# Two heads per step in attention's first pass: row tiles of 64, the causal triangle added by PE, both plain maxima in one operation

**Profile.** One profiled execution on the slowest core, in us unless ns is written; L12 is line 12 of the kernel. 1 busy time (PEld: TensorE's weight loads), 2 busy tenths in 40 slices (PEclk: granted clock), 3 DMA queues, 4 the chain that ended last, 5 costly groups with the idle time before them and its releaser, 6 DMA issues. The chain is left out here.

```text
span 2236.0 us, 36911 instructions
## 1 busy us (share of the span) xinstructions
PE 1888.7 (84%) x13023; PEld 1023.2 (46%) x13023; DVE 1532.1 (69%) x3868; ACT 1043.1 (47%) x1949; POOL 510.6 (23%) x568
## 2 busy tenths in 40 slices
PE   0998847999999999999899688887429788999997
PEld 0565512233333333333333255554329555888864
DVE  7986567888888888888878744477105697344456
ACT  3554414566666666666566534354103354323210
POOL 1432220000000000001410000100550687566620
PEclk9999959999999999999999888999659899999999
DMA  3476551030303021212500172000420522555555
GB/s 94 137 239 222 189 142 30 1 140 8 127 21 117 31 101 47 88 60 73 192 34 11 52 242 90 20 1 1 151 85 4 199 96 88 175 184 187 184 203 206
DMA packets 154471, 238.85 MB, mean 107 GB/s; under 512 B 18067, under 2 KB 123539, under 8 KB 152627
## 3 DMA queue, kind: packets, MB, share of 16 engines
q1 hardware_dynamic: 124434, 158.75, 22.0%
q0 software_dynamic: 21408, 69.36, 8.4%
q10 hardware_dynamic: 8448, 8.39, 1.1%
HBM read 116.23 MB, written 119.82 MB: 106 GB/s over the span
## 5 line engine op out<-in xcount | busy, mean ns | idle before, releaser
L1010 ACT ACTIVATE c_prob<-c_pst 128x512 f32<-128x512 f32 (+1 forms) x1152 | 599.6, 574 | 381.7 <-PE c_pst L968 243.4
L1108 DVE TENSOR_REDUCE c_mx<-c_pf 128x1 f32<-128x512 f32 x768 | 507.6, 684 | 92.4 <-PE c_pf L951 92.3
L951 PE MATMUL c_pf<-c_ka,c_qa 97*128 97x512 bf16 (+3 forms) x1280 | 438.6, 361 | 79.2 <-DVE c_mx L1108 38.2
L968 PE MATMUL c_pst<-c_qa,c_ka 100*128 100x512 bf16 (+3 forms) x1280 | 429.5, 353 | 17.3 <-DMA c_qa<-c_mT 13.7
L951 PEld LDWEIGHTS c_pf<-c_ka,c_qa 97*128 97x128 bf16 x1280 | 121.4, 98 | 403.1 <-DVE c_mx L1108 218.6
L984 PE MATMUL c_po<-c_prob,c_vh 128*32 128x512 f32 (+3 forms) x2560 | 297.1, 546 | 0.0
L1105 DVE CUSTOM_DVE_ANT_0 c_spare<-c_pf,c_cut 128x384 f32<-128x384 f32 (+3 forms) x512 | 243.2, 483 | 42.9 <-PE c_pf L951 41.9
L968 PEld LDWEIGHTS c_pst<-c_qa,c_ka 100*128 100x128 bf16 x1280 | 125.3, 99 | 108.8 <-ACT c_prob L1010 23.9
L899 POOL IOTA c_zero<- 128x24 int32 x6 | 1.3, 215 | 724.9 <-PE c_po L984 724.9
L1915 POOL DMA_INDIRECT s_parts<-x_yr,x_tags x144 | 140.8, 978 | 86.4 <-DVE x_yr L2526 63.0
L2413 PE MATMUL x_ps<-x_gu,x_xs 128*128 x576 | 138.0, 383 | 0.0
(11 more groups left out here) (363 smaller groups left out, 2940.3 us busy)
## 6 DMA issues: line engine op xcount, KB each, us to landing
s_slots<-c_zero POOLq DMA_DIRECT2D x6, 3264.0 KB, 22.9
x_xr<-s_slots SPq DMA_DIRECT2D x72, 272.0 KB
x_rows<-s_parts SPq DMA_DIRECT2D x8, 2048.0 KB, 8.5
c_qa<-s_qs SPq DMA_DIRECT2D x32, 384.0 KB
c_ka<-s_ks SPq DMA_DIRECT2D x32, 384.0 KB
s_vs<-b_va SPq DMA_DIRECT2D x32, 256.0 KB, 3.7
c_vh<-s_vs SPq DMA_DIRECT2D x8, 1024.0 KB, 16.9
s_qs<-b_parts SPq DMA_DIRECT2D x16, 384.0 KB, 2.7
```

The costliest lines, as they stand in the source:

```text
L951: nc.tensor.matmul(pf[:, i % NF, 0:kn], qa[0:R0, s, fh, qt * P:(qt + 1) * P], ka[0:R0, s, fh, k0:k0 + kn], start=True, stop=True).then_inc ...
L968: mm = nc.tensor.matmul(pst[:, u % NS, at:at + qn], ka[0:R1, s, hh, kt * P:(kt + 1) * P], qa[0:R1, s, hh, qb * QB + q0:qb * QB + q0 + qn], ...
L1010: nc.scalar.activation(prob[:, g % NP, hh, 0:w], pst[:, u % NS, 0:w], ACT.Exp).then_inc(exp_ok, 1)
L1108: nc.vector.tensor_reduce(mx[:, fh, qt, part:part + 1], pf[:, i % NF, 0:kn], AX.X, ALU.max).then_inc(max_ok, 1)
```

**Old kernel.**

| what | value |
|---|---|
| time, median of 3 runs | 2235.64 us (2235.44 to 2237.57) |
| the profiled execution: time, span | 2237.71 us, 2236.0 us |
| PE, DVE, ACT busy | 1888.7, 1532.1, 1043.1 us |
| mean granted TensorE clock | 0.941 of full speed |
| first product of the first pass starts, last one starts | 291.9, 1221.0 us |

**Reference program.**

```python
Q = relu(x @ Wq + bq); K = relu(x @ Wk + bk); V = relu(x @ Wv + bv)      # x: 2 x 2048 x 256
scores = jnp.einsum('bqhd,bkhd->bhqk', Qh, Kh) / np.sqrt(dh)             # 16 heads, dh = 16
key_mask = jnp.sign(jnp.abs(jnp.sum(x, axis=-1)))
scores = jnp.where(key_mask[:, None, None, :] == 0, NEG, scores)
scores = jnp.where(tril[None, None, :, :] == 0, NEG, scores)
attn = jax.nn.softmax(scores, axis=-1)
out = jnp.einsum('bhqk,bkhd->bqhd', attn, Vh).reshape(B, T, U)
```

**Change tried.** Heads of the first pass go in pairs. The six part products are cut in two sets of three. A head's first set and the bias row stand in one half of the 128 partitions (the half alternates with the head), its second set and the rows of the maxima in the other half; the 16 rows of a half that hold no parts are ones or zeros. The first pass multiplies the 64 rows of the first set alone, one product per head of the pair in row tiles at 0 and 64, into two banks of one of two slots. The triangle comes from two more products of `negk` with the identity. One reduction gives the plain maxima of both heads. The second pass multiplies all 128 rows. The turned maxima and outputs use the same two slots instead of a bank of their own. Loads and stores of Q and K follow the new layout; the steps of the split of the maxima come two to each step of a pair.

```diff
                     dst = (qs_dram, ks_dram)[i // 2]
                     m = i % 2
                     hi, mid, lo = (parts[:, i, p:p + 1, :] for p in range(3))
-                    dst = dst[:, :, u * CH:(u + 1) * CH][b * C + m * P:b * C + m * P + P]
+                    first, second = (dst[f][b * C + m * P:b * C + m * P + P, :, u * CH:(u + 1) * CH] for f in range(2))
 
                     if i < 2:
-                        rows = ((0, 3, parts[:, i]), (3, 2, parts[:, i, 0:2]), (5, 1, hi))
+                        rows = ((first[:, 0:2], parts[:, i, 0:2]), (first[:, 2:3], hi), (second[:, 0:2], parts[:, i, 1:3]), (second[:, 2:3], hi))
                     else:
-                        rows = ((0, 3, hi.to_broadcast([P, 3, CH])), (3, 2, mid.to_broadcast([P, 2, CH])), (5, 1, lo))
-                    for r0, nr, src in rows:
-                        sp.dma_start(dst[:, r0:r0 + nr, :], src).then_inc(parts_out[i], 16)
+                        rows = ((first[:, 0:2], hi.to_broadcast([P, 2, CH])), (first[:, 2:3], mid), (second[:, 0:1], mid),
+                                (second[:, 1:3], parts[:, i, 0:3:2]))
+                    for to, src in rows:
+                        sp.dma_start(to, src).then_inc(parts_out[i], 16)
...
-    R0, R1 = 6 * D + 1, 6 * D + 4
+    RT, RC = P // 2, P // 2 - 3 * D
     NEG = -2.0 ** 32
     BF16_ONES = 0x3F803F80
     W1 = 512
-    NF, NS = 3, 3
+    NS = 3
...
     first = []
     for qt in range(KT):
-        for hh in range(HQ):
+        for hh in range(0, HQ, 2):
             for i, k0 in enumerate(range(0, (qt + 1) * P, W1)):
                 first.append((hh, qt, k0, min(W1, (qt + 1) * P - k0), i))
...
                 done += 1
+                chain_step()
                 chain_step()
                 if i in done_at:
...
+    uses = [(kind, n * {"first": N1, "rows": NB, "turn": NB}[kind] + a + 1)
+            for kind, n, a, hh in steps if kind in ("first", "rows", "turn")]
...
-    cut = sb("c_cut", [P, W1])
-    spare = sb("c_spare", [P, 2, W1])
...
-    pf = ps("c_pf", [P, NF, W1])
+    pf = ps("c_pf", [P, 2, 2, W1])
     pst = ps("c_pst", [P, NS, QB])
     po = ps("c_po", [P, QB])
-    pm = ps("c_pm", [P, QB])
...
+    main_at = [RT * (hh % 2) for hh in range(HQ)]
+    rest_at = [RT - r for r in main_at]
+    EVEN, ODD = slice(0, HQ, 2), slice(1, HQ, 2)
+    words = lambda a, r0, s, heads: a[r0:r0 + RC, s, heads, :].bitcast(U32)
...
             def load(m, s):
+                of = lambda a, f, hh: a[f][(m * HQ + hh) * 3 * D:(m * HQ + hh + 1) * 3 * D]
...
                 for hh in range(HQ):
-                    h = m * HQ + hh
-                    sp.dma_start(qa[0:6 * D, s, hh, :], qs_dram[bass.ds(h * (6 * D), 6 * D)]).then_inc(qk_in[s][hh], 16)
-                    sp.dma_start(ka[0:6 * D, s, hh, :], ks_dram[bass.ds(h * (6 * D), 6 * D)]).then_inc(qk_in[s][hh], 16)
-                    if hh == 0:
-                        sp.wait_ge(ones_ok[s], 2)
-                    sp.dma_start(ka[6 * D:6 * D + 1, s, hh, :],
-                                 kbias_dram[bass.ds(m * HQ + hh, 1)]).then_inc(qk_in[s][hh], 16)
+                    r = slice(main_at[hh] + RC, main_at[hh] + RT)
+                    sp.dma_start(qa[r, s, hh, :], of(qs_dram, 0, hh)).then_inc(main_in[s][hh], 16)
+                    sp.dma_start(ka[r, s, hh, :], of(ks_dram, 0, hh)).then_inc(main_in[s][hh], 16)
+                sp.wait_ge(main_ok[s], 4)
+                for hh in range(HQ):
+                    sp.dma_start(ka[main_at[hh]:main_at[hh] + 1, s, hh, :],
+                                 kbias_dram[m * HQ + hh:m * HQ + hh + 1]).then_inc(main_in[s][hh], 16)
+                for hh in range(HQ):
+                    r = slice(rest_at[hh] + RC, rest_at[hh] + RT)
+                    sp.dma_start(qa[r, s, hh, :], of(qs_dram, 1, hh)).then_inc(rest_in[s], 16)
+                    sp.dma_start(ka[r, s, hh, :], of(ks_dram, 1, hh)).then_inc(rest_in[s], 16)
                 sp.dma_start(vh[:, s], vs_dram[bass.ds(m, 1)][0]).then_inc(v_in[s], 16)
...
             for s in range(2):
-                nc.gpsimd.memset(ka[6 * D:, s].rearrange("p b t -> p (b t)").bitcast(U32), BF16_ONES).then_inc(ones_ok[s], 1)
-            pool.wait_ge(ones_ok[1], 2)
+                nc.gpsimd.memset(words(ka, 0, s, EVEN), 0).then_inc(main_ok[s], 1)
+                nc.gpsimd.memset(words(ka, RT, s, ODD), 0).then_inc(main_ok[s], 1)
+                nc.gpsimd.memset(words(ka, RT, s, EVEN), BF16_ONES).then_inc(ones_ok, 1)
+                nc.gpsimd.memset(words(ka, 0, s, ODD), BF16_ONES).then_inc(ones_ok, 1)
+            pool.wait_ge(ones_ok, 4)
...
-            turns = rows = 0
+            used = 0
+
+            def free_slot():
+
+                nonlocal used
+                if used >= 2:
+                    kind, count = uses[used - 2]
+                    if kind == "first":
+                        pe.wait_ge(max_ok, count)
+                    elif kind == "rows":
+                        pe.wait_ge(mtake_ok, count)
+                    else:
+                        pe.wait_ge(att_ok, count)
+                used += 1
+                return (used - 1) % 2
+
             for kind, n, a, hh in steps:
                 s = n % 2
                 if kind == "first":
                     fh, qt, k0, kn, _ = first[a]
-                    i = n * N1 + a
                     if qt == 0:
-                        pe.wait_ge(qk_in[s][fh], n // 2 * 48 + 48)
-
-                    wait(pe, max_ok, i - (NF - 1))
-                    nc.tensor.matmul(pf[:, i % NF, 0:kn], qa[0:R0, s, fh, qt * P:(qt + 1) * P], ka[0:R0, s, fh, k0:k0 + kn],
-                                     start=True, stop=True).then_inc(first_ok, 1)
+                        for h in (fh, fh + 1):
+                            pe.wait_ge(main_in[s][h], n // 2 * 48 + 48)
+                    slot = free_slot()
+                    for h in (fh, fh + 1):
+                        r = slice(main_at[h], main_at[h] + RT)
+                        mm = nc.tensor.matmul(pf[:, slot, h - fh, 0:kn], qa[r, s, h, qt * P:(qt + 1) * P], ka[r, s, h, k0:k0 + kn],
+                                              start=True, stop=k0 + kn <= qt * P, tile_position=(main_at[h], 0))
+                    if k0 + kn > qt * P:
+                        for h in range(2):
+                            mm = nc.tensor.matmul(pf[:, slot, h, kn - P:kn], negk[:], idb[:], start=False, stop=True)
+                    mm.then_inc(first_ok, 1)
...
                 elif kind == "rows":
                     pe.wait_ge(split_ok, n * NB + a + 1)
-
-                    wait(pe, att_ok, turns)
-                    nc.tensor.transpose(pmb[0:12 * HQ, 0:P], msp[:].rearrange("p h c t -> p (h c t)"), idb[:]).then_inc(mturn_ok, 1)
-                    rows += 1
+                    slot = free_slot()
+                    nc.tensor.transpose(pf[:, slot, 0, 0:P // 2].bitcast(BF16)[0:12 * HQ], msp[:].rearrange("p h c t -> p (h c t)"),
+                                        idb[:]).then_inc(mturn_ok, 1)
...
-                        mm = nc.tensor.matmul(pst[:, u % NS, at:at + qn], ka[0:R1, s, hh, kt * P:(kt + 1) * P],
-                                              qa[0:R1, s, hh, qb * QB + q0:qb * QB + q0 + qn],
+                        mm = nc.tensor.matmul(pst[:, u % NS, at:at + qn], ka[:, s, hh, kt * P:(kt + 1) * P],
+                                              qa[:, s, hh, qb * QB + q0:qb * QB + q0 + qn],
...
                 elif kind == "turn":
                     pe.wait_ge(take_ok, n * NB + (a + 1))
-
-                    wait(pe, att_ok, turns)
-                    wait(pe, mtake_ok, rows)
+                    slot = free_slot()
                     for t in range(4):
-                        mm = nc.tensor.transpose(pm[:, t * P:(t + 1) * P], osb[:, t * P:(t + 1) * P], idf[:])
+                        mm = nc.tensor.transpose(pf[:, slot, 0, t * P:(t + 1) * P], osb[:, t * P:(t + 1) * P], idf[:])
                     mm.then_inc(turn_ok, 1)
-                    turns += 1
...
             for s in range(2):
-                nc.vector.memset(qa[6 * D:, s].rearrange("p b t -> p (b t)").bitcast(U32), BF16_ONES).then_inc(ones_ok[s], 1)
+                nc.vector.memset(words(qa, 0, s, EVEN), BF16_ONES).then_inc(main_ok[s], 1)
+                nc.vector.memset(words(qa, RT, s, ODD), BF16_ONES).then_inc(main_ok[s], 1)
+                nc.vector.memset(words(qa, RT, s, EVEN), 0).then_inc(rest_ok[s], 1)
+                nc.vector.memset(words(qa, 0, s, ODD), 0).then_inc(rest_ok[s], 1)
...
-            slices = 0
+            slices = used = 0
 
             for j, (kind, n, a, hh) in enumerate(steps):
                 if kind == "score" and j > LAST and hh % 2 == 0 and slices < 5 * H + 4:
                     ahead(slices)
                     slices += 1
+                if kind in ("first", "rows", "turn"):
+                    slot = used % 2
+                    used += 1
                 if kind == "first":
```

(66 more changed lines are left out.)

**Effect.** The edit hardly moved the run time (+0.2%).

The changed kernel takes 2239.29 us (median of 35 runs, 2229.7 to 2246.65), the kernel before 2235.39 us (36 runs on the same chips): ratio 1.002, 95% interval 1.0012 to 1.0028. It is slower by some 4 us, where 85 us less was forecast.

A forecast was written before the change was run, and what follows sets the result against it. DVE was taken as nearest bound, PE close. DVE's 75 us and PE's 85 us less, against 15 to 25 us of costs and ACT taking part, put the stretch at 930 - 85 us: 2150 us, range 2095 to 2205.

The forecast's parts named there:

- DVE is the nearest bound, with PE close: Both attention passes, 292 to 1221 us: DVE, busy 84%, limits first; PE's 96% holds latency and waits.
- row tiles halve the stream of the first pass: First pass on PE: two heads side by side halve some 230 us; less about 30 for triangles, 85 us less.
- DVE's work falls by about 75 us: Attention stretch on DVE: joint maxima save some 30 us, plain operations without triangle or accumulator reads some 45 us.
- the 1.15 to 1.2 estimated back to back: First pass on DVE: one maximum over 1024 elements takes about 1.15 to 1.2 us, against 1.28 for two.
- two shared slots and a later start cost 15 to 25 us: Slots shared with turned maxima and outputs, and a start needing both heads and all biases, cost some 15 to 25 us.
- The way to the other side that was named: Row tiles run one after the other and two slots expose reductions to PE: about 2250 us; slower given 0.07.

**Why the prediction was wrong.**

The forecast was 2150 us, 85 us less; measured were 4 us more, 2239.29 us. The main cause: **PE's stream of products was the nearest limit of this stretch, and the change did not shorten it, since each change between the whole array and row tiles costs 0.1 us.** The budget of PE (the stream is the sum of the distances from the start of one product to that of the next, waits left out):

| what | how many | us |
|---|---|---|
| columns of the first pass, halved by two tiles at once | 557,056 before, half after, at 2.4 GHz | -116 |
| into the row tiles from a whole-array product: 0.311 us instead of 0.216 | 515 | +49 |
| out of them: 0.318 us instead of 0.217 | 633 | +64 |
| triangle products on PE, 0.066 + 0.056 us a pair | 256 | +31 |
| sum | | +28 |

The counts are of neighbouring products in the changed kernel's trace, the distances the usual ones between products of 512 columns; the granted clock was 1.00 in most windows of the stretch in both kernels, so 2.4 GHz holds for the columns. The same sum made from all distances of both traces, each kind of neighbours at its nearly fastest, gives 825 us of stream before and 846 after, of a stretch of 978 and 972 us. So the waits in it shrank from 153 to 126 us, by as much as the stream grew.

Step by step:

- That DVE is the nearest bound, with PE close. This step failed. It was read from DVE's 84% and from PE's waits for free buffers, and PE's 96% was put down to latency. Adding up starts would have put the two level: PE's stream without any wait fills 825 of 978 us, also 84%. Which one holds the time, only runs show. With the reductions reading half their columns, 271 us less of DVE work gave 15 us (some 30 at an equal clock); 31 us less of PE stream (the triangle left out) gave 17 us; and 180 us more of PE stream, from changes of mode put into the kernel before with columns, buffers and reductions as they were, cost 142 us.
- That row tiles halve the stream of the first pass, 85 us less with the triangles, if the tiles overlap. The condition was right: the pair takes 0.39 us, the time of one product. What failed is a missing term, that for changing mode, which was not in the sum at all: 113 us in the table above. The two passes alternate so that nearly every pair stands between whole-array products, and 0.2 us for in and out is what the pair saves at 512 columns (0.22 us), and more than it saves when narrower. Run with scores, first-pass products and triangles all in tiles of one shape and with the same columns, the kernel was 51 us faster than the changed one (48 us with the heads of a pair in the other order); more overlap between tiles accounts for at most 11 us of it. The kernel before, with nothing but such changes of mode put in, was 142 us slower.
- This agrees with the Trainium skill, "TensorEngine Tiling (Array Packing)", section "Key Properties": a change of tiling mode, not of tile, drains the engine. The trace agrees as far as it can: 0.32 us instead of 0.22 pass from start to start at a change of mode, and 3 ns between products in two tiles of one mode. It does not show the drain itself.
- That DVE's work falls by about 75 us. Its busy time in the program fell by 35 us (1532.1 to 1496.9). One operation for both maxima takes 1.22 us, near the 1.15 to 1.2 estimated back to back; the rows of durations overstated the rest, since the separate operations and the reads of the accumulator overlapped each other: 507.6, 243.2 and 42.2 us by rows were 710.5 us together, and are 660.0 us now. The missing 40 us matter little, since 271 us taken from DVE gave 15.
- That two shared slots and a later start cost 15 to 25 us. The start is 5.7 us later (297.6 instead of 291.9 us), as large as the 4 us that the kernel lost, though a difference this small can't be put down to one place from one profile each. DVE waits for PE before the reductions 166 us instead of 134 (102.4 + 63.4 against 92.3 + 41.9), after a product or its triangle. By the end of the first quad the late start is nearly made up (417.2 and 418.5 us). What the slots alone cost was not tried.
- One cost was on no list: the maxima's way back into Q by DMA. PE waits for it once in a quad, 13.6 us in all between 400 and 1200 us where it was 0.8, and the granted clock falls after the longest of these waits; the two quads with a fall take 3 and 6 us more than their neighbours.
- The way to the other side that was named, tiles that run one after the other, didn't happen. The kernel came near its time in another way: the overlap is real, and the way in and out uses it up. Even so the tiles help a little: with all 128 rows and no tiles it was 30 us slower than the changed kernel, 9 of them from a later start and the others most likely because a free slot is refilled 0.22 us later.

**What to carry to other kernels.**

Before a gain is put down to an engine, add up the distances from start to start of its products with the waits left out: a PE at 96% that "only waits for buffers" was 84% full of stream (825 of 978 us), while an 84% busy DVE could lose 271 us of work for 15 us of time. Two engines at the same share are told apart by a run that takes work from one alone. Compare such runs by stretches of equal granted clock: a wait of a few us more can lower the clock and hide part of a gain. Row tiles pay where products of one mode stand together; where they alternate one by one with whole-array products, count 0.1 us for each way in and each way out, against 0.22 us saved by a pair of 512 columns. If they must alternate, either all neighbours take the same tiling mode or the pairs stand in longer rows; the second was not tried here.

**What the runs showed of the hardware.**

- A change between the whole array and row tiles of 64 costs 0.095 us on the way in and 0.1 us on the way out, at 512 columns and at the full clock, with one product in the tiles or with two. At 128 columns it is about the same: 0.15 instead of 0.06 us on the way in.
- The way into and out of the 32-wide column tiles of the products with V costs as much, in both kernels: 0.309 us from a score of 512 columns to them instead of 0.216, and 0.525 us from one of their sets to a whole-array product instead of 0.433 to the next set.
- Products of 512 columns follow each other after 0.22 us in one mode and take 0.38 to 0.39 us, with 64, 97, 100 or 128 rows; fewer rows alone save nothing.
- Products in different row tiles overlap even when they come from different passes: a score in the tile at 64 and a first-pass product in the tile at 0 started together at 560.04 us.
- Products in different row tiles need not start in the order of the program. With the tile at 64 first in each pair, the second product, in the tile at 0, started before the first in 212 of 384 pairs, by 0.22 us in the median. A signal on the last product of such a pair does not say that the first has started.
- The granted clock fell from 1.00 to 0.50 for some us after PE had stood idle, in the changed kernel after idle stretches of 2.3 and 5.5 us.
